# Inverse roots of the norms moved from GpSimd to ScalarE in an eight-core perceiver layer

## The chip, the cores and the metric

The kernel runs on the 8 cores of one Trainium2 chip, each core on its own 4 of the 32 batch rows, with no exchange between them. The time is in microseconds on the device, that of the slowest core. Before the change the median of 3 runs is 312.15 us (311.26 to 312.35). The engines are called as in the profile: PE is TensorE (PEld its weight loads), DVE is VectorE, ACT is ScalarE, POOL is GpSimd, SP is SyncE.

## The reference

One perceiver layer, cut to what matters here:

```python
x = x + xattn(layernorm(x), ctx, ...)   # grouped-query attention, rms_norm on q, k and k_ctx
x = x + scan(layernorm(x), ...)         # selective scan
x = x + ffn(layernorm(x), ...)          # self-attention, then 16 experts (top 6) and a shared one

def rms_norm(x, w, eps=1e-6):
    var = jnp.mean(jnp.square(x), axis=-1, keepdims=True)
    return x * jax.lax.rsqrt(var + eps) * w
def _layernorm(x, axis=-1, eps=1e-05):
    m = jnp.mean(x, axis=axis, keepdims=True)
    v = jnp.var(x, axis=axis, keepdims=True)
    return (x - m) / jnp.sqrt(v + eps)
```

x is (32, 64, 256), the context (32, 128, 256), all float32. Each norm needs the inverse root of a mean square or a variance: one value per token (and per head in cross-attention).

## The kernel before

Each core has 256 tokens, two tiles of 128, and the program is four blocks one behind the other, with all engines meeting between them: cross-attention (names `xa_`), the scan (`ss_`, its inputs `si_`), self-attention (`sa_`) and the experts (`me_`). Each engine has one instruction stream written out by hand; semaphores order them against each other, and nothing is scheduled by a planner.

**Weights.** 53 pieces of up to 128x1024 pass through a ring of 12 slots. SP loads each (`load`), ACT rounds it to its high part (`round`, L110), and DVE or POOL makes the low part as raw minus high (`rest`, L115). A matmul of the accurate kind takes three passes over the parts.

**Cross-attention.** A prologue (projections of steps 0 and 1) is followed by `run(s)` for 8 steps, each one group of 4 query heads on one tile. While step s does its softmax, the projections of step s + 2 are made (s = 0 to 5). For a projection, DVE applies the rotation (L525 to L528, into `xa_t`), ACT squares the heads with a sum (L397, into `xa_ss`), copies the context values (L412) and copies the turned queries to `xa_QT` (L422). POOL's `norms(s)` then adds the two halves of the rotation (L684 for the four query heads, L693 for the key), makes `var` by an addition (L673) and `rs` by a power of -0.5 (L675), and scales (L679, into `xa_qn`); first for the four query heads (128x4), then for the key and the two context keys (128x3). PE turns `xa_qn` (L785, L792) one step later. In the prologue POOL also makes the layer norm's deviation of tile 1 (`deviation(1)`, L661 and L663) between `norms(0)` and `norms(1)`, and DVE's order there is: rotation of step 1, low part of the second context tile (L501), normalisation of tile 1 (L512), copy of the turned keys (L555), context keys times weight (L540), rotation of the key, maxima (L564).

DVE's order in a step: reciprocals, rotation of step s + 2's queries (L525 to L528), a `rest` (L115; two in step 1, for instance), copy of turned probabilities (`xa_PT`, L592), context keys (L540), copy of turned keys (`xa_KT`, L555), low output (L602), rotation of the key, maxima (L564). ACT's: exponentials (L430), scaling (L436), `round`, copy to `xa_PT` (L456), squares and context values of step s + 2, `xa_QT`, high output (L468), square of the key, `round`. In steps 0, 1 and 2 POOL issues one software DMA for a table (L707) ahead of `norms(s + 2)`.

**Self-attention and experts** each begin with a norm over the whole 256-wide token. In self-attention POOL makes `sa_rr` (L1309, L1311), which DVE waits for (L1266), and then `sa_rstd` (L1312, L1314); PE meanwhile runs six matmuls on the identity (`keep_warm`, L134) and then turns `sa_xn` (L1365). In the experts ACT sums squares (L1459), POOL makes `me_rr` (L1572, L1574), DVE scales (L1497), PE turns (L1621).

## Time and profile before

| | |
|---|---|
| median of 3 runs | 312.15 us (311.26 to 312.35) |
| the profiled execution's own time | 312.29 us |
| its span, slowest core (core 2) | 310.1 us; the cores lie at 306.9 to 310.1 |
| PE busy, matmuls | 264.6 us (85%) |
| PE busy, weight loads | 242.4 us (78%) |
| DVE busy | 193.6 us (62%), 428 instructions |
| ACT busy | 175.0 us (56%), 542 instructions |
| POOL busy | 169.2 us (55%), 187 instructions |

The span runs from a core's first to its last instruction; the time of the run has 2.19 us around it. Busy shares are averages over four blocks with different limits, so they say little about any one of them. A row of the timeline gives start, duration, engine, line, operation, what is written and read, and in brackets how long the engine had stood idle and who ended that. Rows overlap by some 0.1 us where an engine begins one instruction while the last drains.

### The profile page before, as it was taken

The numbers are of one execution on the slowest core, as the hardware profiler recorded it, in microseconds if no ns is written. First come the engines' busy times: TensorE is split into PE (matmuls) and PEld (weight loads), VectorE is DVE, ScalarE is ACT, GpSimd is POOL, SyncE is SP. The second block draws the span as 40 slices with busy tenths as digits, with TensorE's granted clock in tenths as the row PEclk, the third lists the DMA queues.
The fourth block names the chain that finished last, engine by engine and source line by source line (L and its number), as shares of the span: only waits on it lengthen the run. The fifth ranks groups of instructions, "written<-read, shape, count | busy, mean of one in ns | idle before, by whom it ended". The sixth has DMA issues, their size and how long they took to land. (4 is left out here: it accounts for less than half of the span.)

```text
span 310.1 us, 5566 instructions; the slowest of 8 cores (306.9 to 310.1 us)
## 1 busy us (share of the span) xinstructions
PE 264.6 (85%) x1922; PEld 242.4 (78%) x1922; DVE 193.6 (62%) x428; ACT 175.0 (56%) x542; POOL 169.2 (55%) x187
## 2 busy tenths in 40 slices
PE   4696998899897895856858899999998699999995
PEld 4474877698786784645638799999998699999994
DVE  3576777776776448997995344443444346767672
ACT  3455785786786386736510265555555256666631
POOL 3399586976787232546562056777665205444432
PEclk9869999999999599695665999999999999999999
DMA  5996742520252022000000020433343506654001
GB/s 148 307 321 236 171 144 69 188 70 1 68 201 71 0 70 70 0 2 0 0 0 2 0 70 2 138 118 104 101 101 104 154 0 159 190 168 149 2 0 36
DMA packets 9883, 28.97 MB, mean 93 GB/s; under 512 B 1184, under 2 KB 2592, under 8 KB 9632
## 3 DMA queue, kind: packets, MB, share of 16 engines
q1 hardware_dynamic: 9024, 26.16, 27.2%
q0 software_dynamic: 688, 2.39, 3.1%
q8 instruction: 16, 0.26, 0.4%
q14 instruction: 11, 0.09, 0.1%
q10 hardware_dynamic: 144, 0.07, 0.1%
HBM read 29.13 MB, written 0.26 MB: 95 GB/s over the span
## 5 line engine op out<-in xcount | busy, mean ns | idle before, releaser
L115 POOL TENSOR_TENSOR w_low<-w_raw,w_high 128x1024 fp32r<-128x1024 f32 (+1 forms) x23 | 51.4, 2236 | 14.7 <-ACT w_high L110 13.7
L110 ACT ACTIVATE w_high<-w_raw 128x1024 fp32r<-128x1024 f32 (+1 forms) x53 | 50.2, 950 | 6.1 <-DMA w_raw<-w_attn_dram 6.1
L1578 POOL TENSOR_TENSOR me_HH<-me_hw,me_HH 128x256 fp32r<-128x256 f32 x25 | 22.2, 887 | 37.0 <-ACT me_HH L1480 36.9
L115 DVE TENSOR_TENSOR w_low<-w_raw,w_high 128x768 fp32r<-128x768 f32 (+1 forms) x30 | 38.3, 1279 | 6.3 <-ACT w_high L110 6.3
L126 PE MATMUL sa_J<-sa_HT,w_high 128*128 128x256 f32 x128 | 24.7, 291 | 0.8 <-DVE sa_HT L1273 0.8
L1317 POOL TENSOR_TENSOR sa_PR<-sa_PR,sa_rinv 128x256 f32<-128x256 f32 x16 | 9.8, 613 | 28.0 <-DVE sa_rinv L1250 28.0
L1101 PE MATMUL ss_Y<-ident,ss_cs 128*128 128x128 f32 x64 | 16.2, 405 | 8.8 <-POOL ss_cs L1068 8.8
L979 ACT ACTIVATE ss_decay<-si_dt,A 128x126 f32<-128x126 f32 x64 | 19.5, 386 | 7.5 <-POOL si_dt L263 4.7
L1068 POOL TENSOR_TENSOR ss_cs<-ss_cy 128x256 f32<-128x256 f32 x14 | 14.4, 1030 | 16.2 <-DVE ss_cy L1015 16.2
L1028 DVE TENSOR_TENSOR_SCAN ss_state<-ss_decay,ss_bx 128x512 f32<-128x512 f32 x16 | 21.7, 1354 | 2.1 <-POOL ss_bx L1057 2.1
L126 PE MATMUL me_ACC<-w_high,me_HH 128*128 128x256 f32 x100 | 22.2, 285 | 0.2
L1101 PEld LDWEIGHTS ss_Y<-ident,ss_cs 128*128 128x128 f32 x64 | 12.7, 282 | 11.5 <-POOL ss_cs L1068 11.3
L126 PE MATMUL xa_J<-w_high,xa_XT 128*128 128x256 f32 (+1 forms) x60 | 19.8, 382 | 1.3 <-DVE xa_XT L517 0.9
L1480 ACT ACTIVATE me_HH<-me_hw 128x256 fp32r<-128x256 f32 x25 | 10.5, 418 | 18.1 <-DVE me_hw L1545 17.7
L126 PEld LDWEIGHTS sa_J<-sa_HT,w_high 128*128 128x128 f32 x128 | 19.5, 189 | 1.0 <-DVE sa_HT L1273 1.0
L1207 ACT ACTIVATE sa_PR<-sa_S,sa_nmax 128x128 f32<-128x128 f32 x32 | 11.5, 363 | 14.2 <-DVE sa_nmax L1245 14.2
L126 PE MATMUL me_G<-me_HT,w_high 128*128 128x256 f32 x100 | 18.8, 281 | 0.4 <-ACT me_sg L1474 0.4
L126 PE MATMUL me_U<-me_HT,w_high 128*128 128x256 f32 x100 | 18.6, 279 | 0.0
L1545 DVE TENSOR_TENSOR me_hw<-me_C,me_hu 128x256 f32<-128x256 f32 x22 | 9.3, 425 | 14.4 <-PE me_C L1607 14.3
L126 PE MATMUL sa_J<-sa_HT,w_low 128*128 128x256 f32 x64 | 17.9, 280 | 0.0
L1245 DVE TENSOR_REDUCE sa_nmax<-sa_S 128x2 f32<-128x256 f32 x16 | 6.8, 425 | 17.6 <-PE sa_S L1349 17.6
L126 PEld LDWEIGHTS me_ACC<-w_high,me_HH 128*128 128x128 f32 x100 | 17.0, 188 | 0.9 <-POOL me_HH L1578 0.5
(248 smaller groups left out, 884.0 us busy)
## 6 DMA issues: line engine op xcount, KB each, us to landing
w_raw<-w_attn_dram SPq DMA_DIRECT2D x28, 512.0 KB, 5.2
w_raw<-w_moe_dram SPq DMA_DIRECT2D x25, 384.0 KB, 3.7
sel_e<-sel_e_dram POOLq DMA_DIRECT2D x1, 1408.0 KB, 6.2
sel_bc<-sel_bc_dram POOLq DMA_DIRECT2D x1, 768.0 KB, 8.0
xa_ctx_raw<-ctxT_dram SPq DMA_DIRECT2D x2, 256.0 KB, 8.9
plain<-plain_dram SPq DMA_DIRECT2D x1, 324.0 KB, 17.4
X<-x_dram SPq DMA_DIRECT2D x2, 128.0 KB, 6.7
xa_tab<-rope_norm_dram SPq DMA_DIRECT2D x1, 256.0 KB, 7.1
```

The source lines that it names most:

```text
L110: act.activation(self.part(HI, j), self.raw(j), ACT.Copy).then_inc(self.rounded, 1)
L115: engine.tensor_tensor(self.part(LO, j), self.raw(j), self.part(HI, j), ALU.subtract).then_inc(self.ready(j)[0], 1)
L126: last = pe.matmul(out, lhs(a), rhs(b), start=start and (a, b) == THREE[0], stop=stop and (a, b) == THREE[-1], **kw)
L979: last = act.activation(decay[q % DECAY_RING][:, m, :, 1:], inputs[t].dt[:, half, :].rearrange("p (b l) -> p b l", l=LEN)[:, :, 1:], ACT.E ...
L1028: dve.tensor_tensor_scan(state[q % RING][:].rearrange("p m t -> p (m t)"), decay[q % DECAY_RING][:].rearrange("p m b l -> p (m b l)"), bx[ ...
L1068: pool.tensor_tensor(cs[q % RING][:], cy[q % RING][:, 0:2, :], cy[q % RING][:, 2:4, :], ALU.add).then_inc(cs_full, 1)
L1101: mm = pe.matmul(Y[:, t, half, :], cs[q % RING][:, m, :], ident[:], start=False, stop=q % PER_HALF == PER_HALF - 1 and m == 1, skip_group_ ...
L1207: last = act.activation(PR[h % 2][:, t, :], S[h % 2][:, t * P:(t + 1) * P], ACT.Exp, bias=nmax[h % 2][:, t:t + 1], accum_out=rsum[h % 2][: ...
L1317: pool.tensor_tensor(PR[h % 2][:], PR[h % 2][:], rinv[h % 2][:, :, None].broadcast_to([P, NT, P]), ALU.mult).then_inc(pr_full, 1)
L1480: act.activation(HH[i % 2][:, HI], hw[i % 2][:], ACT.Copy).then_inc(hh_hi, 1)
L1545: dve.tensor_tensor(hw[i % 2][:], C[c_bank(i)][:, 0:TOKENS], hu[i % 2][:], ALU.mult).then_inc(hw_full, 1)
L1578: pool.tensor_tensor(HH[i % 2][:, LO], hw[i % 2][:], HH[i % 2][:, HI], ALU.subtract).then_inc(hh_full, 1)
```

## The change

The addition and the power on POOL become two activations on ACT: `Ln` of the sum with the small constant as bias, and `Exp` of -0.5 times that. In cross-attention `root` stands behind the squares of the query heads and behind the square of the key; `var` and `rs` are doubled, as ACT now writes them a step ahead of POOL's reading. POOL keeps the two additions of the rotation and the two scalings. In self-attention and the experts ACT does the same for the token norms. The layer norms of the first tile pair (L661, L663) and of the scan (L189, L191) stay on POOL.

```diff
         def project_q(s):
...
                 last.then_inc(J_act[bank], 1)
+                act.wait_ge(J_act[bank], n + 1)
+                root(s, 0, 0, 4)
+
+            def root(s, which, at, end):
+
+                n = 2 * s + which
+                act.activation(var[s % 2][:, at:end], ss[s % 2][:, at:end, 0], ACT.Ln, bias=eps[:, 0:1]).then_inc(var_full, 1)
+                act.wait_ge(var_full, n + 2)
+                act.activation(rs[s % 2][:, at:end], var[s % 2][:, at:end], ACT.Exp, scale=-0.5).then_inc(rs_full, 1)
...
                 square(s, 4, J[bank][:, 0:HD]).then_inc(J_act[bank], 1)
+                act.wait_ge(J_act[bank], n + 1)
+                root(s, 1, 4, 7)
...
             def norms(s):
-                def roots(n, at, end):
-
-                    pool.tensor_tensor(var[:, at:end], ss[s % 2][:, at:end, 0], eps[:, at:end], ALU.add).then_inc(var_full, 1)
-                    pool.wait_ge(var_full, n + 2)
-                    pool.tensor_tensor(rs[:, at:end], var[:, at:end], mhalf[:, at:end], ALU.pow).then_inc(rs_full, 1)
-                    pool.wait_ge(rs_full, n + 1)
...
-                pool.wait_ge(J_act[bank_q], n_q + 1)
-                roots(2 * s, 0, 4)
+                pool.wait_ge(rs_full, 2 * s + 1)
...
-                pool.wait_ge(J_act[bank], n + 1)
-                roots(2 * s + 1, 4, 7)
+                pool.wait_ge(rs_full, 2 * s + 2)
...
 # self-attention, ACT
+            act.wait_ge(var_full, 1)
+            act.wait_ge(mv_full, 1)
+            act.activation(rr[:], mv[:, :, 1], ACT.Ln, scale=1.0 + RMS_EPS, bias=rr_eps[:, 0:1]).then_inc(var_full, 1)
+            act.wait_ge(var_full, 2)
+            act.activation(rr[:], rr[:], ACT.Exp, scale=-0.5).then_inc(rr_full, 1)
+            act.activation(rstd[:], mv[:, :, 1], ACT.Ln, bias=ln_eps[:, 0:1]).then_inc(var_full, 1)
+            act.wait_ge(var_full, 3)
+            act.activation(rstd[:], rstd[:], ACT.Exp, scale=-0.5).then_inc(rstd_full, 1)
...
 # self-attention, POOL
-            pool.tensor_scalar(rr[:], mv[:, :, 1], 1.0 + RMS_EPS, RMS_EPS * LN_EPS, ALU.mult, ALU.add).then_inc(var_full, 1)
-            pool.wait_ge(var_full, 2)
-            pool.tensor_tensor(rr[:], rr[:], mhalf[:], ALU.pow).then_inc(rr_full, 1)
-            pool.tensor_tensor(rstd[:], mv[:, :, 1], ln_eps[:], ALU.add).then_inc(var_full, 1)
-            pool.wait_ge(var_full, 3)
-            pool.tensor_tensor(rstd[:], rstd[:], mhalf[:], ALU.pow).then_inc(rstd_full, 1)
...
 # experts, ACT
             last.then_inc(msq_full, 1)
+            act.wait_ge(cw_set, 1)
+            act.wait_ge(msq_full, 1)
+            act.activation(rr[:], msq[:], ACT.Ln, bias=eps[:, 0:1]).then_inc(rr_full, 1)
+            act.wait_ge(rr_full, 1)
+            act.activation(rr[:], rr[:], ACT.Exp, scale=-0.5).then_inc(rr_full, 1)
...
 # experts, POOL
-            pool.wait_ge(msq_full, 1)
-            pool.tensor_tensor(rr[:], msq[:], eps[:], ALU.add).then_inc(rr_full, 1)
-            pool.wait_ge(rr_full, 1)
-            pool.tensor_tensor(rr[:], rr[:], mhalf[:], ALU.pow).then_inc(rr_full, 1)
```

How the streams stand in one step of cross-attention. First POOL's instructions of one `norms` and the `rest` behind it, before:

```order
L684 TENSOR_TENSOR xa_t<-xa_t 128x512
L673 TENSOR_TENSOR xa_var<-xa_ss,xa_eps 128x4
L675 TENSOR_TENSOR xa_rs<-xa_var,xa_mhalf 128x4
L679 TENSOR_TENSOR xa_qn<-xa_t,xa_rs 128x512
L693 TENSOR_TENSOR xa_t<-xa_t 128x128
L673 TENSOR_TENSOR xa_var<-xa_ss,xa_eps 128x3
L675 TENSOR_TENSOR xa_rs<-xa_var,xa_mhalf 128x3
L679 TENSOR_TENSOR xa_qn<-xa_t,xa_rs 128x384
L115 TENSOR_TENSOR w_low<-w_raw,w_high 128x1024
```

and changed (L690, L685 and L698 are the L684, L679 and L693 of before):

```order
L690 TENSOR_TENSOR xa_t<-xa_t 128x512
L685 TENSOR_TENSOR xa_qn<-xa_t,xa_rs 128x512
L698 TENSOR_TENSOR xa_t<-xa_t 128x128
L685 TENSOR_TENSOR xa_qn<-xa_t,xa_rs 128x384
L115 TENSOR_TENSOR w_low<-w_raw,w_high 128x1024
```

Four small instructions are gone from each of the eight `norms`. On ACT, from the copy to `xa_PT` to the `round` that ends a step, before:

```order
L456 ACTIVATE xa_PT<-xa_T 128x512
L397 ACTIVATE xa_sq,xa_ss<-xa_J 128x128 x6
L412 ACTIVATE xa_VC<-xa_J 128x256
L422 ACTIVATE xa_QT<-xa_T 128x4x2x64
L468 ACTIVATE xa_OT<-xa_PO 128x2x4x64
L397 ACTIVATE xa_sq,xa_ss<-xa_J 128x128
L110 ACTIVATE w_high<-w_raw 128x1024
```

and changed (L398, L422, L434, L468 and L480 are L397, L412, L422, L456 and L468 of before):

```order
L468 ACTIVATE xa_PT<-xa_T 128x512
L398 ACTIVATE xa_sq,xa_ss<-xa_J 128x128 x4
L412 ACTIVATE xa_var<-xa_ss,xa_eps 128x4
L414 ACTIVATE xa_rs<-xa_var 128x4
L398 ACTIVATE xa_sq,xa_ss<-xa_J 128x128 x2
L422 ACTIVATE xa_VC<-xa_J 128x256
L434 ACTIVATE xa_QT<-xa_T 128x4x2x64
L480 ACTIVATE xa_OT<-xa_PO 128x2x4x64
L398 ACTIVATE xa_sq,xa_ss<-xa_J 128x128
L412 ACTIVATE xa_var<-xa_ss,xa_eps 128x3
L414 ACTIVATE xa_rs<-xa_var 128x3
L110 ACTIVATE w_high<-w_raw 128x1024
```

The first pair stands behind four squares and ahead of the two context squares, the context values and the queries' copy; the second behind the key's square and ahead of the `round` and the next step's exponentials. Over the whole program ACT has two table loads before and two now, at the same places.

## Rows read from the trace of the kernel before

**Rows 1.** The page's chain that ended last, its shares by line.
```profile
PE me_G L126 6%; PE me_U L126 6%; PE me_ACC L126 6%; PE me_C L1607 1%; PE me_C L1628 0%; ACT me_sqs L1459 0%; DVE me_XF L1500 0%; POOL me_HH L1578 0%; POOL me_rr L1574 0%; PE me_G L1621 0%; ACT me_HT L1463 0%; DVE me_hw L1545 0%; ACT me_HH L1480 0%; DVE X L1560 0%; DVE me_xn L1497 0%
```
**Rows 2.** Groups by line, POOL, cross-attention: count, busy us, mean ns, idle before.
```profile
L675 POOL TENSOR_TENSOR xa_rs<-xa_var,xa_mhalf 128x4 f32<-128x4 f32 (+1 forms) x16 | 15.9, 994 | 1.3
L679 POOL TENSOR_TENSOR xa_qn<-xa_t,xa_rs 128x512 f32<-128x512 f32 (+1 forms) x16 | 15.0, 939 | 1.3
...
L673 POOL TENSOR_TENSOR xa_var<-xa_ss,xa_eps 128x4 f32<-128x4 f32 (+1 forms) x16 | 6.8, 424 | 3.1 <-ACT xa_sq L397 3.1
```
**Rows 3.** Timeline, experts' start: start us, duration us, engine, line, instruction, idle before.
```profile
244.18 0.19 ACT L1459 ACTIVATION_READ_ACCUMULATOR me_sqs<-X 128x1 f32 x1
245.52 0.62 DVE L1497 TENSOR_SCALAR me_xn<-X,me_rr 128x256 f32<-128x256 f32 x2 [2.34 <-POOL me_rr L1574]
```
**Rows 4.** Timeline, self-attention's start, DVE and PE.
```profile
168.72 0.73 DVE L1266 TENSOR_SCALAR sa_xn<-X,sa_mv,sa_rr 128x256 f32<-128x256 f32 x2 [1.19 <-POOL sa_rr L1311]
...
167.91 1.49 PE L134 MATMUL sa_S<-ident 128*128 128x128 f32 x6
169.19 1.12 PE L1365 MATMUL sa_J<-ident,sa_xn 128*128 128x128 f32 x4
```
**Rows 5.** Timeline, cross-attention step 3, DVE.
```profile
67.85 0.41 DVE L528 TENSOR_TENSOR xa_t<-xa_J,xa_sinw 128x256 f32<-128x256 f32 x1
68.59 2.12 DVE L115 TENSOR_TENSOR w_low<-w_raw,w_high 128x1024 fp32r<-128x1024 f32 x1 [0.32 <-ACT w_high L110]
...
71.24 0.41 DVE L540 TENSOR_TENSOR xa_t<-xa_J,xa_tab 128x256 f32<-128x256 f32 x1
72.02 0.56 DVE L555 COPY xa_KT<-xa_T 128x384 f32<-128x384 f32 x1 [0.37 <-PE xa_T L794]
```
**Rows 6.** Timeline, the same step, POOL.
```profile
68.35 1.28 POOL L684 TENSOR_TENSOR xa_t<-xa_t 128x512 f32<-128x512 f32 x1
```
**Rows 7.** Timeline, the same step, ACT.
```profile
69.92 0.31 ACT L397 ACTIVATE xa_sq<-xa_J 128x128 f32<-128x128 f32 x1
...
70.42 0.44 ACT L412 ACTIVATE xa_VC<-xa_J 128x256 f32<-128x256 f32 x1
...
75.78 0.42 ACT L430 ACTIVATE xa_PR<-xa_S,xa_nmax 128x192 f32<-128x192 f32 x1 [0.87 <-DVE xa_nmax L564]
```
**Rows 8.** Timeline, step 2, DVE.
```profile
56.05 0.41 DVE L528 TENSOR_TENSOR xa_t<-xa_J,xa_sinw 128x256 f32<-128x256 f32 x1
56.79 2.66 DVE L115 TENSOR_TENSOR w_low<-w_raw,w_high 128x1024 fp32r<-128x1024 f32 x1 [0.33 <-ACT w_high L110]
```
**Rows 9.** Timeline, steps 1 and 2, POOL.
```profile
44.13 1.28 POOL L684 TENSOR_TENSOR xa_t<-xa_t 128x512 f32<-128x512 f32 x1
...
56.41 0.64 POOL L707 DMA_DIRECT2D sel_e<-sel_e_dram  x1
57.07 1.29 POOL L684 TENSOR_TENSOR xa_t<-xa_t 128x512 f32<-128x512 f32 x1
```
**Rows 10.** Timeline, cross-attention's prologue, all engines.
```profile
22.35 1.14 DVE L501 TENSOR_TENSOR xa_CT<-xa_ctx_raw,xa_CT 128x512 fp32r<-128x512 f32 x1
...
23.98 0.42 ACT L412 ACTIVATE xa_VC<-xa_J 128x256 f32<-128x256 f32 x1
...
24.12 1.28 POOL L684 TENSOR_TENSOR xa_t<-xa_t 128x512 f32<-128x512 f32 x1
24.20 1.35 DVE L512 TENSOR_SCALAR xa_xn<-X,xa_mv,xa_rstd 128x256 f32<-128x256 f32 x1 [0.72 <-POOL xa_rstd L663]
...
25.94 0.41 DVE L540 TENSOR_TENSOR xa_t<-xa_J,xa_tab 128x256 f32<-128x256 f32 x1
...
28.59 0.41 ACT L430 ACTIVATE xa_PR<-xa_S,xa_nmax 128x192 f32<-128x192 f32 x1
```
**Rows 11.** Timeline, small activations: without, then with, a per-partition bias.
```profile
117.22 0.22 ACT L495 ACTIVATE A<-plain 128x32 f32<-128x32 f32 x1
...
249.33 0.27 ACT L1466 ACTIVATE me_prob<-me_C,me_top 128x16 f32<-128x16 f32 x1 [1.93 <-DVE me_top L1512]
```

More of the change, by code:

```diff
@@ L1137, in self_attention @@
         ident, ident_r, mask_r, ln1 = (tables[n] for n in ("ident", "ident_r", "smask_r", "ln1"))
-        scrap, mhalf = sb("scrap", [P, 1]), sb("mhalf", [P, NT])
+        scrap, rr_eps = sb("scrap", [P, 1]), sb("rr_eps", [P, NT])
         ln_eps = sb("ln_eps", [P, NT])
```

12 lines of the change are left out of this document (6 added, 6 removed).

## The prediction

> **What bounds the kernel now.** I read the chain of waits first. It goes back only to the start of the experts, since all engines meet between blocks. There it is the matmuls' from end to end, but for a thin beginning in which POOL's `me_rr` appears [rows 1]: so in the experts the root is on the path, once. For the other blocks the timeline by engine has to be followed. The groups by line give what the change takes from POOL in cross-attention: 16 powers of 0.99 us and 16 additions of 0.42 us, 22.7 us [rows 2]. That is a bound on nothing, as POOL stands idle in each step; the question is which of these 22.7 us somebody waits for.
>
> In steps 3 to 5 of cross-attention the path is mostly DVE's. Its `rest` takes 2.12 us (68.59 to 70.71) [rows 5]. POOL's sum of the rotation, L684, began ahead of it and ran to 69.63 [rows 6], so `rest` stood still for 1.04 us and then took 1.08. The two exclude each other here: DVE reading two SBUF tensors and POOL reading SBUF. The copy to `xa_PT` follows, then PE turns the keys, which DVE's copy to `xa_KT` waits for (0.37 us) [rows 5], and ACT waits 0.87 us for the maxima before its exponentials [rows 7].
>
> **The price of a root on ACT.** The trace has no `Ln` or `Exp` on 128x4. The nearest rows are 0.22 us for an activation on 128x32 without a bias operand and 0.27 us for one on 128x16 with one [rows 11]; I take 0.27 for `Ln` and 0.22 for `Exp`. Each waits for the engine's own write before. That wait has no row; it lies between nothing and the 0.09 us in which POOL's L684 follows DVE's L528 (68.26 to 68.35) [rows 5, 6], and I take 0.04. A pair is 0.57 us, between 0.44 and 0.72.
>
> The page "ScalarE: Activation LUTs" of the Trainium skill, section "What ACT_TABLE_LOAD costs", has 0.28 us for an activation with such a bias and 0.19 for one without: an estimate of 0.55 with the same waits, which changes the sum by under 0.1 us.
>
> **Experts.** The squares' sum ends at 244.37 and DVE begins at 245.52 [rows 3], 1.15 us in which POOL wakes, adds and takes the power. With the pair and 0.04 to DVE it is 0.61: a gain of **0.54** (0.39 to 0.71). PE's warm-up matmuls are over by then (DVE's work is what PE waits for), and all behind them is the chain, so the gain stays.
>
> **Self-attention.** DVE would get `sa_rr` about as much earlier as there. But its first half of `sa_xn` ends at about 169.1, and the warm-up matmuls, six records of some 0.25 us, hold PE until about 169.2, when the turning begins [rows 4]. PE is late next. I take **0.05**; both ends are 0 and 0.6, the latter if the warm-ups run at the higher of TensorE's two clocks there.
>
> **Cross-attention, steps 3 to 5 and 0.** L684 starts 0.09 us behind DVE's L528, so POOL is already waiting for DVE there; that it is free earlier starts nothing earlier, and `rest` remains at 2.12. Gain 0.
>
> **Steps 1 and 2.** In step 2 L528 ends at 56.46, but L684 begins at 57.07 only [rows 8, 9], as POOL first issues a software DMA, 56.41 to 57.05, which itself stands behind the key's roots. `rest` began at 56.79 and takes 2.66. L684's 1.29 is its usual length although `rest` had begun 0.28 ahead of it; so the pair of ports was not `rest`'s by then, and I read the DMA's issue as what held it. With the key's power and addition gone (about 1 us, by the means of [rows 2]), POOL is as much ahead, the issue ends by about 56.0, and L684 starts at 56.55, 0.52 earlier. `rest` then is as in step 3: it ends **0.52** earlier. Step 1 has the same order, L684 at 44.13 behind its DMA [rows 9]; again **0.52**. Bounds: 0 and 0.6 each.
>
> The page "SBUF — State Buffer", section "Who interferes with whom", says that a `tensor_tensor` on DVE takes only the shared pair's read interface while descriptor writing needs the write interface. By that rule the issue couldn't hold `rest`, these two terms would fall out, and the time would be about 310.4. The unstretched 1.29 speaks against it.
>
> **The prologue.** Before, POOL's chain is the late one: roots and scaling of step 0, then `deviation(1)`, then L684 of step 1 at 24.12 to 25.40. DVE's L501 takes 1.14 beside it, L512 waits 0.72 for the deviation and then stands until L684 is through, ending at 25.55; the keys' copy follows it at once, and the first exponentials come at 28.59 [rows 10]. With two pairs of small instructions gone (about 2 us), scaling and deviation are done before the rotation of step 1 ends (about 22.4, where L501 begins). L684 can then begin behind that rotation or behind L501, at 22.5 to 23.5, end at 23.8 to 24.8, and L512 0.15 later, as now. The keys' copy gains 0.55 to 1.5 us. ACT puts the other limit: its context values of step 1 end at 24.40, with one root ahead of them at 24.97, and L540, which needs them, stood at 25.94 [rows 10], so it can gain 0.97 at most; the maxima come behind both. I take **1.1** for the start of step 0, between 0.55 and 1.5.
>
> **What hides the roots on ACT.** A root of the queries delays the context values: 70.42 + 0.44 = 70.86 becomes 71.43, and L540 needs them. L540 stood at 71.24, ending at 71.65, and the next on DVE, the copy to `xa_KT`, began at 72.02 [rows 5, 7]. So 0.72 us of a root are free there. The key's root delays `round` and the exponentials, which have 0.87 [rows 7]. At 0.57 both cover it, at the upper bound of 0.72 just so; what is beyond 0.72 is paid in each of six steps. Behind the root in ACT's queue are also the queries' copy and the high output, which PE, not ACT, sets.
>
> **The sum.** 1.1 + 0.52 + 0.52 + 0.05 + 0.54 = 2.73 us. The profiled execution took 312.29, so 309.56; that execution is 0.14 above the median of the runs shown, and against the median it is **309.4 us**. The lower ends give 0.55 + 0 + 0 + 0 + 0.39 = 0.94 (311.2), the upper ends 1.5 + 1.2 + 0.6 + 0.71 = 4.0 (308.1).
>
> **The rivals.**
> *A: only part of it arrives.* The prologue's gain is used up by PE (scores and the turning of tile 1 stand behind the projection of step 1), or the steps' gain is, because the DMA's issue was not what held `rest`. One of them missing gives 310.5. For it: `rest` is held by a cause that I only infer. Chance 0.17.
>
> *B: nothing but the experts' gain.* 311.6, the same within 0.5%, which is about what a measurement of this kernel can tell from no change. For it: PE is 85% busy and may simply wait elsewhere. Against: in steps 1 to 5 its keys' turning waits for DVE. Chance 0.15.
>
> *C, slower: the scaling gets ahead of `rest`.* Free of its power, POOL's scaling L679 (0.94 us) [rows 2] comes right behind the root. If the root is ready before L684 ends at 69.63, POOL can go on without a gap, and `rest` waits 0.94 us more in each of six steps: 5.6 - 2.7 = 2.9 us lost, 315.1. It decides at 69.63: the fifth square begins at 69.92 [rows 7], the root could not end before about 70.4, and `rest` has the ports from 69.63 to 70.71. So 0.8 us speak against it. Chance 0.06.
>
> The same page of the Trainium skill says "Issue order, not op shape, decides who blocks", by which C turns on just these 0.8 us; the 1.04 and 1.08 us of step 3 [rows 5, 6] agree with it.
>
> *D: a root costs more than its cover.* At 1.2 us a pair, 0.5 x 6 would eat the gain; no row comes near, and the order of instructions has no table load more. Chance 0.02.
>
> **How the numbers follow.** The forecast, 309.4, has 0.60, of which some lies lower, where the warm-ups of self-attention are over early. Faster by over 0.5% (below 310.6) are the forecast and two thirds of A, and a little of B: 0.74. The same: the rest of A and B, 0.19. Slower: C and part of D, 0.07. The range is 308.2 to 311.6: it takes in the upper ends but for the last tenths, A and B, and leaves out C and D.
>
> **What would show it.** POOL has 38 instructions fewer (about 149) and ACT 38 more (about 580), with no third table load. `Ln` and `Exp` are together 0.5 us without gap. The first exponentials stand near 27.5 instead of 28.59. `rest` of step 2 takes about 2.1 and not 2.66, and the steps from then on keep their distance. DVE's first `me_xn` follows the squares' sum by 0.6 us. In self-attention the turning follows the warm-ups, not DVE. I am wrong if exponentials stand idle less than 0.2 us for the maxima (ACT has become the bound), if DVE's L540 ends after the keys are turned, or if `rest` exceeds 2.2 us in steps 3 to 5 (POOL has moved in front).

## The result and the profile after

The changed kernel takes **308.78 us** (median of 4 runs, 308.36 to 309.8) against 312.21 us of the kernel before, run beside it (311.26 to 312.35): a ratio of **0.990** with a 95% interval of 0.988 to 0.992, 3.4 us faster. The forecast was 309.4 us. The medians here and below leave out executions in a slower state, in which the cores of one die show a lower clock.

The profiled execution took 308.54 us; its slowest core is core 5, with a span of 306.3 us (before: core 2, 310.1 us). From the page of the changed kernel, the busy time of each engine:

```profile
PE 263.1 (86%) x1922; PEld 240.7 (79%) x1922; DVE 193.2 (63%) x428; ACT 184.5 (60%) x580; POOL 144.1 (47%) x149
```

POOL has 38 instructions fewer and ACT 38 more, as the diff says. The busy time of no engine shows the gain; the timeline has to be followed from stage to stage. Its rows for core 5 of the changed kernel in the prologue and in steps 1 and 2 (columns as in the rows ahead of the prediction):

```profile
22.84 0.68 DVE L514 TENSOR_TENSOR xa_CT<-xa_ctx_raw,xa_CT 128x512 fp32r<-128x512 f32 x1
23.00 1.65 POOL L690 TENSOR_TENSOR xa_t<-xa_t 128x512 f32<-128x512 f32 x1 [0.77 <-DVE xa_t L541]
23.43 1.36 DVE L525 TENSOR_SCALAR xa_xn<-X,xa_mv,xa_rstd 128x256 f32<-128x256 f32 x1
...
23.88 0.22 ACT L398 ACTIVATION_READ_ACCUMULATOR xa_sq<-xa_J 128x1 f32 x1
24.13 0.30 ACT L412 ACTIVATE xa_var<-xa_ss,xa_eps 128x4 f32<-128x4 f32 x1
24.46 0.21 ACT L414 ACTIVATE xa_rs<-xa_var 128x4 f32<-128x4 f32 x1
24.57 0.26 ACT L398 ACTIVATE xa_sq<-xa_J 128x128 f32<-128x128 f32 x1
24.72 0.54 DVE L568 COPY xa_KT<-xa_T 128x384 f32<-128x384 f32 x1
...
25.36 0.56 PE L809 MATMUL xa_S<-xa_KT,xa_QT 128*128 128x192 f32 x2 [0.23 <-issue]
...
27.56 0.38 ACT L394 ACTIVATE xa_XT<-xa_J 128x256 fp32r<-128x256 f32 x1 [1.28 <-PE xa_J L725]
27.84 0.41 ACT L442 ACTIVATE xa_PR<-xa_S,xa_nmax 128x192 f32<-128x192 f32 x1
...
54.10 0.60 POOL L711 DMA_DIRECT2D sel_e<-sel_e_dram  x1
55.23 1.27 POOL L690 TENSOR_TENSOR xa_t<-xa_t 128x512 f32<-128x512 f32 x1 [0.53 <-DVE xa_t L541]
55.50 2.08 DVE L115 TENSOR_TENSOR w_low<-w_raw,w_high 128x1024 fp32r<-128x1024 f32 x1 [0.36 <-ACT w_high L110]
```

and two of core 2 of the kernel before, in the prologue:

```profile
25.47 0.55 DVE L555 COPY xa_KT<-xa_T 128x384 f32<-128x384 f32 x1
...
26.12 0.56 PE L805 MATMUL xa_S<-xa_KT,xa_QT 128*128 128x192 f32 x2 [1.49 <-issue]
```

- **Prologue** [rows 10]: DVE's normalisation of the second tile (L525, before L512) had waited 0.72 us for POOL's deviation; now it follows DVE's own L514 at once. L514 takes 0.68 us where it took 1.14. L525 still takes 1.36 us and ends 0.14 us behind POOL's rotation sum (L690, 23.00 to 24.65), which is the one that came forward. The keys' copy behind it starts 3.15 us behind the second rotation (which starts at 21.57 here, at 21.07 before) where it was 4.40. That is the whole gain of 1.25 us: PE's scores follow the keys' copy, PE's turning of the second tile follows the scores, and ACT copies that tile (L394) just ahead of its first exponentials.
- **The root on ACT** is the pair of rows at 24.13 and 24.46. A square follows the last one's accumulator row by a start-to-start distance of 0.09 or 0.10 us elsewhere; here it starts 0.69 us behind that row, so a root delays ACT's queue by 0.59 us.
- **Step 2** [rows 8, 9]: POOL has issued the table (L711) 1.1 us ahead of its rotation sum (L690), so the sum starts 0.27 us ahead of DVE's `rest` and not 0.28 behind it; `rest` takes 2.08 us where it took 2.66. In both kernels `rest` ends 1.08 or 1.09 us behind the end of that sum.

The same core in the step in which DVE makes the skip diagonals (L587), s = 4:

```profile
84.68 0.83 POOL L685 TENSOR_TENSOR xa_qn<-xa_t,xa_rs 128x384 f32<-128x384 f32 x1
85.46 2.39 POOL L115 TENSOR_TENSOR w_low<-w_raw,w_high 128x1024 fp32r<-128x1024 f32 x1
85.47 2.66 DVE L587 TENSOR_SCALAR diag<-ident,plain 128x128 f32<-128x128 f32 x2
88.05 0.21 DVE L572 RECIPROCAL xa_rinv<-xa_rsum 128x2 f32<-128x2 f32 x2
89.09 0.66 PE L818 MATMUL xa_T<-ident,xa_PR 128*128 128x128 f32 x4 [1.65 <-ACT xa_PR L448]
...
90.72 1.26 DVE L115 TENSOR_TENSOR w_low<-w_raw,w_high 128x1024 fp32r<-128x1024 f32 x1 [1.20 <-ACT w_high L110]
```

and core 5 of the kernel before there:

```profile
87.41 0.47 DVE L574 TENSOR_SCALAR diag<-ident,plain 128x128 f32<-128x128 f32 x2
...
88.53 2.39 POOL L115 TENSOR_TENSOR w_low<-w_raw,w_high 128x1024 fp32r<-128x1024 f32 x1
```

This is a loss that the change brings. POOL is through with the key's root and scaling earlier, so its own `rest` (L115) begins 0.01 us ahead of the diagonals, where it used to begin 1.12 us behind them. The two `tensor_scalar` take 2.66 us in place of 0.47 (the first 2.47, the second 0.27), the reciprocals behind them are late, ACT's scaling waits for those, and PE for ACT (1.65 us idle). The next `rest` on DVE finds POOL's sum all but done (it ends at 90.89) and takes 1.26 us in place of 2.1, which gives 0.85 us of it back.

Self-attention's and the experts' beginning, core 5 of the changed kernel:

```profile
164.25 1.58 PE L134 MATMUL sa_S<-ident 128*128 128x128 f32 x12 [1.03 <-PEq L924]
165.95 0.73 DVE L1280 TENSOR_SCALAR sa_xn<-X,sa_mv,sa_rr 128x256 f32<-128x256 f32 x2 [0.66 <-ACT sa_rr L1221]
166.42 0.76 PE L1369 MATMUL sa_J<-ident,sa_xn 128*128 128x128 f32 x4 [0.59 <-DVE sa_xn L1280]
...
241.05 0.19 ACT L1463 ACTIVATION_READ_ACCUMULATOR me_sqs<-X 128x1 f32 x1
...
241.89 0.61 DVE L1506 TENSOR_SCALAR me_xn<-X,me_rr 128x256 f32<-128x256 f32 x2 [1.84 <-ACT me_rr L1469]
```

In the experts DVE follows the squares' sum by 0.65 us (241.24 to 241.89) where it was 1.15 [rows 3]. In self-attention the warm-ups (L134) here end at 165.83, so the turning waits for DVE (0.59 us), not for the warm-ups as it did on core 2 before [rows 4]. The row of the warm-ups there begins at its window's edge: all twelve records took 2.90 us, from 166.50 on, with the granted clock at 0.50. Here they take 1.58 us at 1.00.

The last stage that differs is the end of cross-attention. The windows of core 2 of the kernel before, its slowest, with the granted clock of PE as the third number from the end:

```profile
100.00:103.00 3.00, 1.33 (x9) 0.89 (x9) 1.71 (x6) 2.84 (x7) 2.73 (x3) 0.86 0.00 0
103.00:106.00 3.00, 3.00 (x11) 2.53 (x12) 1.53 (x3) 0.60 (x1) 0.00 (x0) 0.50 0.00 0
106.00:109.00 3.00, 3.00 (x11) 2.64 (x11) 0.56 (x1) 0.41 (x1) 0.00 (x0) 0.51 0.00 0
```

and of core 5 of the changed kernel, its slowest:

```profile
100.00:103.00 3.00, 2.10 (x12) 1.56 (x11) 1.88 (x3) 2.17 (x4) 0.75 (x2) 0.87 0.00 0
103.00:106.00 3.00, 3.00 (x12) 2.56 (x11) 0.82 (x2) 0.00 (x0) 0.00 (x0) 0.56 0.00 0
106.00:109.00 3.00, 3.00 (x24) 2.97 (x23) 1.62 (x3) 2.66 (x8) 0.77 (x1) 1.00 0.04 8
```

Read as a mix of the two levels (1.2 and 2.4 GHz), the clock is at the lower one for over 6 us in the one and for some 3.4 us in the other. On four of the changed kernel's eight cores (0, 2, 3, 6) it stays at 1.00 there, and so it does on two of the kernel before (0, 4).

Put together, slowest core against slowest core. Each figure is the distance between the starts of two rows of the timeline; a step runs from the `rest` of `run(s)` on DVE to that of the next step:

| stretch | before, core 2 | after, core 5 | difference | forecast |
|---|---|---|---|---|
| to DVE's rotation of the second query (arrival of inputs) | 21.07 | 21.57 | +0.50 | |
| from there to the first exponentials | 7.52 | 6.27 | -1.25 | -1.1 |
| to the first `rest` of `run(0)`, and step 0 | 15.27 | 15.28 | 0 | 0 |
| step 1, step 2 | 12.93, 11.80 | 12.38, 11.24 | -1.11 | -1.04 |
| step 3 | 11.27 | 11.23 | -0.04 | 0 |
| steps 4 and 5 (with the diagonals) | 11.27, 11.25 | 12.75, 10.40 | **+0.63** | 0 |
| last `rest` to the residual (clock) | 16.71 | 15.72 | -0.99 | 0 |
| residual to self-attention's statistics (scan) | 47.41 | 47.41 | 0 | 0 |
| statistics to `sa_xn` | 2.22 | 1.70 | -0.52 | -0.54 |
| `sa_xn` to the experts' last square | 75.16 | 74.79 | -0.37 | +0.49 |
| squares to `me_xn` | 1.64 | 1.15 | -0.49 | -0.54 |
| to the end of DVE's last sum | 61.75 | 61.78 | 0 | 0 |

The differences add to -3.6 us, and the spans differ by 3.8; the other 0.2 lie behind DVE's last sum, where the output leaves (2.84 us before, 2.60 after). (The forecast for self-attention, 0.05 in all, is divided into what DVE gains and what PE's warm-ups keep.)

On all eight cores of both executions the stretches are the same within 0.05 us, but for five, in which cores differ from one another: the arrival of inputs (18.3 to 22.9 us over all the runs here); the stretch to the first exponentials in the kernel **before** (7.5 us on four cores, 7.85 on two, 9.5 and 9.8 on the other two; after: 6.27 or 6.28 on all eight); the stretch behind that, on core 4 of the kernel before alone (16.40 us for 15.28; its granted clock is 0.50 from 25 to 35 us); the end of cross-attention (14.12, 15.4 to 15.7, or 16.71); and `sa_xn` to the squares (74.8, or 75.15 on four cores of the kernel before). The time of a run is that of whichever core draws worst.

### The profile page after: what moved, and what is told of

Its sections match the earlier page's. It is cut to its first block and busy times, and to the rows that moved or that the text cites. A ratio compares the mean times of both kernels' runs of the same rounds, so it can differ in the third digit from the quotient of the medians.

```text
span 306.3 us, 5566 instructions; the slowest of 8 cores (302.8 to 306.3 us)
## 1 busy us (share of the span) xinstructions
PE 263.1 (86%) x1922; PEld 240.7 (79%) x1922; DVE 193.2 (63%) x428; ACT 184.5 (60%) x580; POOL 144.1 (47%) x149
## 3 DMA queue, kind: packets, MB, share of 16 engines
q0 software_dynamic: 688, 2.39, 3.4%
## 5 line engine op out<-in xcount | busy, mean ns | idle before, releaser
L115 POOL TENSOR_TENSOR w_low<-w_raw,w_high 128x1024 fp32r<-128x1024 f32 (+1 forms) x23 | 51.4, 2233 | 14.1 <-ACT w_high L110 13.1
L115 DVE TENSOR_TENSOR w_low<-w_raw,w_high 128x768 fp32r<-128x768 f32 (+1 forms) x30 | 36.3, 1213 | 8.2 <-ACT w_high L110 8.2
L1105 PE MATMUL ss_Y<-ident,ss_cs 128*128 128x128 f32 x64 | 17.2, 425 | 7.2 <-POOL ss_cs L1072 7.2
L1105 PEld LDWEIGHTS ss_Y<-ident,ss_cs 128*128 128x128 f32 x64 | 13.5, 300 | 10.1 <-POOL ss_cs L1072 9.9
L685 POOL TENSOR_TENSOR xa_qn<-xa_t,xa_rs 128x512 f32<-128x512 f32 (+1 forms) x16 | 14.9, 934 | 11.4 <-ACT xa_rs L414 9.7
L1211 ACT ACTIVATE sa_PR<-sa_S,sa_nmax 128x128 f32<-128x128 f32 x32 | 11.5, 364 | 14.1 <-DVE sa_nmax L1259 14.1
```

The lines of the kernel that those rows point to most:

```text
L115: engine.tensor_tensor(self.part(LO, j), self.raw(j), self.part(HI, j), ALU.subtract).then_inc(self.ready(j)[0], 1)
L685: return pool.tensor_tensor(qn[s % 2][:, heads, :], t1[s % 2][:, heads, :], rs[s % 2][:, heads, None].broadcast_to([P, heads.stop - heads. ...
L1105: mm = pe.matmul(Y[:, t, half, :], cs[q % RING][:, m, :], ident[:], start=False, stop=q % PER_HALF == PER_HALF - 1 and m == 1, skip_group_ ...
L1211: last = act.activation(PR[h % 2][:, t, :], S[h % 2][:, t * P:(t + 1) * P], ACT.Exp, bias=nmax[h % 2][:, t:t + 1], accum_out=rsum[h % 2][: ...
```

## The experiments

The table's stretches are read on all eight cores of each run; where one number is given, all eight agree within 0.05 us. A ratio is to the kernel before on the same chip, beside which each group ran; as the groups ran on different chips, ratios compare better between them than times.

**Cross-attention alone.** The kernel before, with the change's parts in cross-attention only; `sa_rr`, `sa_rstd` and `me_rr` stay with POOL.

```diff
+                root(s, 0, 0, 4)
...
+                root(s, 1, 4, 7)
...
-                roots(2 * s, 0, 4)
+                pool.wait_ge(rs_full, 2 * s + 1)
```

> Only the cross-attention's roots are on ScalarE; those of self-attention and experts stay on GpSimd. Theory 1 (terms add up, with a loss that the prediction did not have): the trace of the changed kernel shows the first exponentials 0.75 to 1.17 us earlier, the steps 1 and 2 shorter by 0.56 and 0.57, and the step in which VectorE makes the skip diagonals longer by a net 0.62, because GpSimd's remainder of a weight now runs at the same time; so 1.3 to 1.7 us are gained, 310.5 to 310.9 us, the two tensor_scalar of the diagonals take about 2.7 us together, and the step with them lasts about 12.7 us between two remainders on VectorE. Rival (the prediction's own sum, nothing lost there): 2.1 us are gained, 310.1 us, and the diagonals take 0.5 us as before.

309.76 us, ratio 0.992 (0.989 to 0.995): 2.7 us faster. The trace has the stretches of the changed kernel to the end of cross-attention, with the diagonals at 2.66 or 2.67 and the steps 4 and 5 at 12.74 and 10.40, and those of the kernel before behind it. So the loss at the diagonals is real, against the rival; but the gain is larger than Theory 1 summed, though its interval (1.7 to 3.6 us) reaches down to that. From the trace the stretches give 1.25 + 1.11 + 0.04 - 0.63 = 1.8 us. What Theory 1 left out is that the slow cores of the kernel before in the prologue (9.1 us and more) are gone; the experiment on the clock in the prologue, below, gives what they cost. That this makes up the difference is likely, but no run shows it alone.

**Self-attention and experts alone.** The counterpart.

```diff
+            act.activation(rr[:], mv[:, :, 1], ACT.Ln, scale=1.0 + RMS_EPS, bias=rr_eps[:, 0:1]).then_inc(var_full, 1)
...
+            act.activation(rr[:], msq[:], ACT.Ln, bias=eps[:, 0:1]).then_inc(rr_full, 1)
...
-            pool.tensor_tensor(rr[:], msq[:], eps[:], ALU.add).then_inc(rr_full, 1)
```

> Only the roots of self-attention and experts are on ScalarE; the cross-attention keeps GpSimd's addition and power. Theory 1 (as the trace of the changed kernel reads): self-attention gains 0.5 us or more, since VectorE normalises 0.66 us behind the aggregation where it was 1.18, and TensorE's turning follows it with 0.6 us of VectorE's idle time where it was 1.1; the experts gain 0.50; in all 1.0 to 1.3 us, 310.9 to 311.2 us. Rival (the prediction: TensorE's warm-ups are late next in self-attention, 0.05 there): 0.6 us are gained, 311.6 us.

311.67 us, ratio 0.997 (0.995 to 0.999): 0.9 us faster, between the two, with an interval that holds both. The trace has 1.70 and 1.15 us on all cores, as after. From `sa_xn` to the squares seven cores have 74.8 us and one 75.58, on which the warm-ups run at the lower clock and the turning stands behind them. So both theories hold, each on the cores with its clock: from the statistics to the squares it is 76.5 us after at the higher clock against 77.0 before (0.5 gained), and 77.3 against 77.4 at the lower (0.1 gained).

**The diagonals in another place.** The changed kernel, and as a control the kernel before, with

```diff
                 if s + 1 < XA_STEPS:
                     k_copy(s + 1)
+                if s == TILE0_LAST - 1:
+                    skip_diagonals()
                 dve.wait_ge(ot_hi, s + 1)
...
-                if s == TILE0_LAST - 1:
-                    skip_diagonals()
```

> The changed kernel, with the skip diagonals on VectorE moved within the same step from behind the maxima to behind the copy of the keys, where VectorE waits 0.94 us for ScalarE and GpSimd has nothing to do for 2.9 us. Theory 1 (the diagonals wait for GpSimd's remainder, and everything behind them on VectorE with them): the two take 0.5 to 0.6 us, that step lasts 11.3 us between two remainders where it was 12.75, the next remainder takes 2.1 us again where it was 1.26, and the time falls by about 0.6 us to 308.2. Rival (the step is long for another reason, ScalarE's roots in it for instance): the step stays near 12.7 us and the time within 0.2 us of 308.8.

> The kernel before, with the same move of the skip diagonals. Control of the run above. Theory 1: the diagonals did not collide there (0.47 us for two, and GpSimd's remainder began 1.1 us behind them), so the step keeps its 11.27 us and the time stays within 0.3 us of 312.2. Rival (the place behind the maxima is itself the cost, whoever makes the roots): 0.4 to 0.6 us are gained here too, 311.6 to 311.8 us.

On the changed kernel the diagonals take 0.47 us and the steps 4 and 5 take 11.24 and 11.22 us: 22.45 against 23.15, **0.70 us** less, on every core. Core 4 of that run:

```profile
81.20 0.47 DVE L587 TENSOR_SCALAR diag<-ident,plain 128x128 f32<-128x128 f32 x2
82.23 0.69 DVE L617 TENSOR_TENSOR xa_OT<-xa_PO,xa_OT 128x512 fp32r<-128x512 f32 x1 [0.55 <-ACT xa_OT L480]
...
84.84 2.39 POOL L115 TENSOR_TENSOR w_low<-w_raw,w_high 128x1024 fp32r<-128x1024 f32 x1
...
85.45 0.17 DVE L572 RECIPROCAL xa_rinv<-xa_rsum 128x2 f32<-128x2 f32 x1 [0.51 <-ACT xa_PR L442]
...
88.58 2.08 DVE L115 TENSOR_TENSOR w_low<-w_raw,w_high 128x1024 fp32r<-128x1024 f32 x1 [0.37 <-ACT w_high L110]
```

DVE still has 0.55 us to wait for ACT behind the diagonals, so they cost nothing there. The time is 308.27 us, ratio 0.987 (0.984 to 0.990) against 0.990 (0.988 to 0.992) of the changed kernel. The two intervals overlap; the trace is the evidence. In the control the steps keep 11.26 and 11.25 us and the time is 312.87 us, ratio 1.002 (1.000 to 1.004). (The diagonals take 0.77 us there, beside POOL's scaling, and DVE waits for ACT behind them too.) So the place behind the maxima cost nothing before: the loss is the meeting with POOL's `rest`, which the change brought about.

**The diagonals in another form**, at their old place:

```diff
-                    last = dve.tensor_scalar(tables["diag"][:, j, :], ident[:], tables["skip"][:, j:j + 1], None, ALU.mult)
+                    last = dve.tensor_tensor(tables["diag"][:, j, :], ident[:], tables["skip"][:, j:j + 1].broadcast_to([P, P]), ALU.mult)
```

> The changed kernel, with the skip diagonals made at the same place by tensor_tensor with the column broadcast, in place of tensor_scalar. Theory 1 (tensor_scalar is shut out for the whole of GpSimd's remainder, tensor_tensor is held as well, since VectorE's own remainder also takes 2.1 us beside one of GpSimd's instructions and 1.26 alone): the two take 2.4 to 2.9 us again, the step stays at 12.7 us and the time at 308.8. Rival (only the form with one tensor operand is shut out): the two take 0.5 to 0.9 us, the step lasts 11.3 to 11.7 us, and the time falls by 0.4 to 0.6 us. The Trainium skill, "SBUF — State Buffer", section "Who interferes with whom", says that an instruction of VectorE with two inputs in SBUF contends with one of GpSimd that reads there; by that it is theory 1.

On core 5:

```profile
85.22 2.53 POOL L115 TENSOR_TENSOR w_low<-w_raw,w_high 128x1024 fp32r<-128x1024 f32 x1
85.23 2.67 DVE L587 TENSOR_TENSOR diag<-ident,plain 128x128 f32<-128x128 f32 x2
```

Theory 1: the same 2.67 us, the same 12.75 us for step 4, and 309.3 us, ratio 0.991 (0.988 to 0.994). So a pair of instructions that takes 0.47 us elsewhere ends only behind an instruction of POOL that takes 2.4, in either form. The row merges the two, and inside it the forms differ, on all eight cores: of the `tensor_scalar` the first waits (2.47 us) and the second takes 0.27; of the `tensor_tensor` the first takes its 0.28 us, POOL's `rest` becomes 0.15 us longer (2.53 for 2.39), and the second waits (2.48 us). The Trainium skill's page "SBUF — State Buffer", section "Who interferes with whom", says of VectorE's two-port modes that the one that issues second waits for the whole instruction of the other; the run shows the same length of wait for `tensor_tensor`, of which the page says that it contends with reads by GpSimd.

**The table transfers later**, on the kernel before and on the changed one: POOL's three software DMAs are issued behind its `rest` of step 5.

```diff
-                if s < len(CONVERTED_TABLES):
-                    table, source = CONVERTED_TABLES[s]
-                    pool.dma_start(tables[table][:], d[source]).then_inc(tables["converted_in"], 16)
...
+                if s == TILE0_LAST:
+                    for table, source in CONVERTED_TABLES:
+                        pool.dma_start(tables[table][:], d[source]).then_inc(tables["converted_in"], 16)
```

> The kernel before, with GpSimd's three table transfers of the steps 0, 1 and 2 issued together in step 5, behind its remainder, where it has time; they are read in the scan alone. Theory (the prediction's cause for steps 1 and 2: the issue of 0.64 us makes GpSimd's rotation sum late, and VectorE's remainder waits for that sum): between the starts of VectorE's remainders step 1 lasts 12.4 us instead of 12.94 and step 2 11.25 instead of 11.81, the remainders take 3.2 for two and 2.1 instead of 3.8 and 2.65, and the time falls by 1.1 us from that of before, without any root being moved. Rival (GpSimd's roots themselves fill its steps 1 and 2): 12.9 and 11.8 us stay, and the time.

> The changed kernel, with the three table transfers of GpSimd issued in step 5, as in the run on the kernel before. Theory 1 (the roots' move and the tables' move remove the same 0.57 us in each of the steps 1 and 2, by taking GpSimd's work ahead of its rotation sum, so they don't add): the steps stay at 12.38 and 11.24 us and the time within 0.3 us of 308.8. Rival (the roots' move removes something else there): the steps fall to 11.9 and 10.7 us, and the time by 1.1.

On the kernel before, step 1 falls to 12.40 us and step 2 to 11.26 without a root moved, just what the change gives. Core 3 of that run in step 2, where DVE's `rest` took 2.66 us [rows 8]:

```profile
55.84 1.29 POOL L684 TENSOR_TENSOR xa_t<-xa_t 128x512 f32<-128x512 f32 x1
...
56.11 2.10 DVE L115 TENSOR_TENSOR w_low<-w_raw,w_high 128x1024 fp32r<-128x1024 f32 x1 [0.35 <-ACT w_high L110]
```

On the changed kernel the move changes neither step (12.35 to 12.38 and 11.22 to 11.24 us). The two moves thus remove the same 1.1 us, and it is the issue ahead of POOL's sum that cost them.

The first of these runs shows one thing more: whether the issue itself holds `rest` up. In step 6 POOL's three issues stand together, from 100.75 to 102.45 us on core 3, and DVE's `rest` of that step lies wholly beside them:

```profile
101.17 1.23 DVE L115 TENSOR_TENSOR w_low<-w_raw,w_high 128x1024 fp32r<-128x1024 f32 x1 [1.15 <-ACT w_high L110]
101.36 0.55 POOL L713 DMA_DIRECT2D smask_r<-smask_dram  x1
```

It takes 1.23 us on all eight cores, as long as in the kernel before, where no issue stands beside it (1.22 or 1.23). So the issue alone does not hold `rest`. What it does is to take 0.64 us of POOL, and the sum behind it comes late; `rest` then waits for the end of the sum. Why `rest`, which began 0.28 us ahead in [rows 8, 9], did not go first there is not shown.

The times are 311.10 us, ratio 0.997 (0.994 to 1.000), and 309.99 us, ratio 0.991 (0.988 to 0.994). Both gain less than was expected, because the end of cross-attention becomes longer: on cores whose clock stays up it takes 14.55 us in the first run (six cores) and 14.32 in the second (five), and 14.12 in every other run. The deviation of the scan's layer norm on POOL stands behind the three issues there, and DVE's normalisation waits for it: it starts 2.17 us behind `rest` in the first run and 1.94 in the second, 1.75 in the kernel before. In the first run the scan is also 0.3 and 1.1 us longer on two cores; why is not shown.

**Each root twice.** In the changed kernel's cross-attention, a second pair into tiles that nobody reads:

```diff
+                act.activation(var2[s % 2][:, at:end], ss[s % 2][:, at:end, 0], ACT.Ln, bias=eps[:, 0:1]).then_inc(var2_full, 1)
+                act.wait_ge(var2_full, n + 1)
+                act.activation(rs2[s % 2][:, at:end], var2[s % 2][:, at:end], ACT.Exp, scale=-0.5)
                 act.activation(var[s % 2][:, at:end], ss[s % 2][:, at:end, 0], ACT.Ln, bias=eps[:, 0:1]).then_inc(var_full, 1)
```

> The changed kernel, with each root of the cross-attention made twice on ScalarE, the first time into tiles that nobody reads: 0.59 us more for each of the 16, as the squares that follow a root started 0.59 later in the trace of the changed kernel. It measures how much of ScalarE's time is still covered. Theory 1 (the trace: in a step ScalarE waits for the maxima for 0.32 us where it was 0.88, and VectorE waits 0.2 us for the context values): about 0.6 us of every step's 1.18 lie on the path, the steps 0 to 5 last 11.7 to 12.1 us where they last 11.23, and the time is 3 to 5 us longer, 312 to 314. Rival (ScalarE has cover of 1.2 us or more a step, since VectorE's remainder is late next): the steps stay at 11.2 to 11.4, and the time within 1 us of 308.8.

The rival: 308.32 us, ratio 0.988 (0.984 to 0.991). The second pair holds ACT's queue for less than the first, 0.41 to 0.45 us and not 0.59, so a root costs 1.0 us here in all. The steps 1 to 4 last 12.39, 11.25, 11.25 and 12.76 us, 0.02 more; the steps 0 and 5 and the prologue 0.2, 0.2 and 0.1 more (on core 7 the prologue takes 0.5 more and step 0 no more). Core 0 in step 3:

```profile
66.37 2.11 DVE L115 TENSOR_TENSOR w_low<-w_raw,w_high 128x1024 fp32r<-128x1024 f32 x1 [0.35 <-ACT w_high L110]
...
69.66 0.42 DVE L558 TENSOR_TENSOR xa_t<-xa_J,xa_tab 128x256 f32<-128x256 f32 x1 [0.59 <-ACT xa_VC L427]
70.00 0.55 DVE L573 COPY xa_KT<-xa_T 128x384 f32<-128x384 f32 x1
70.64 0.60 ACT L485 ACTIVATE xa_OT<-xa_PO 128x512 fp32r<-128x512 f32 x1 [0.53 <-PE xa_PO L834]
71.28 0.69 DVE L620 TENSOR_TENSOR xa_OT<-xa_PO,xa_OT 128x512 fp32r<-128x512 f32 x1 [0.72 <-ACT xa_OT L485]
```

DVE waits 0.59 us for the context values where it waited 0.20, and its copy of the keys starts 3.63 us behind `rest`, not 3.38. But the next on DVE waits for the high output on ACT, and that one for PE (0.53 us). It starts 4.91 us behind `rest` against 4.88. So the late context values eat idle time of DVE. The other root, the key's, eats ACT's own idle time ahead of the exponentials: 0.88 us before, 0.31 in the changed kernel, none that the profile shows here. That cover is used up: the exponentials start 0.62 us behind the maxima's start, not 0.59.

**The clock at the end of cross-attention.** The changed kernel, with

```diff
+                if s == TILE0_LAST + 1:
+                    refill(pe, j_use["scan0"], J_act, J_dve)
+                    keep_warm(pe, scan_banks[0], ident, 6)
                 p_turn(s, 0)
...
                 if s == TILE0_LAST + 1:
-                    refill(pe, j_use["scan0"], J_act, J_dve)
                     first.turn(pe, scan_banks[0])
```

> The changed kernel, with six warm-up matmuls more on TensorE in step 6, in the 1.55 us in which it waits for ScalarE's scaled probabilities, into a bank that is free by then (the refill of that bank is moved up to them). Theory 1 (the last two steps cost 14.12 us from VectorE's last remainder to the residual where the granted clock stays at 1.00 in step 6, and 15.7 where it falls to 0.56 to 0.87 there, behind TensorE's idle time): the clock of step 6 stays at 1.00 on all cores, all eight show 14.1 us, and the time falls by 1.0 to 1.6 us, to 307.2 to 307.8. Rival (the fall comes from elsewhere, and TensorE's idle time is not what brings it): some of the cores still show 15.7 us, and the time stays within 0.3 us of 308.8.

Theory 1: 14.12 to 14.14 us on all eight cores, and **307.17 us**, ratio 0.985 (0.982 to 0.988), 1.6 us under the changed kernel. Core 5 of the run, to be held against the windows of core 5 above:

```profile
100.00:103.00 3.00, 2.20 (x15) 1.90 (x16) 2.42 (x4) 1.25 (x3) 0.03 (x1) 1.00 0.00 0
103.00:106.00 3.00, 3.00 (x22) 2.92 (x21) 1.85 (x4) 2.19 (x5) 0.29 (x1) 1.00 0.03 8
```

**The clock in the prologue.** The kernel before, with four warm-ups ahead of the first scores:

```diff
             project_kv(1)
+            keep_warm(pe, S[0].rearrange("p a n -> p (a n)"), ident, 4)
             scores(0)
```

> The kernel before, with four warm-ups of TensorE ahead of the first scores, where it waits 1.0 to 1.4 us for GpSimd's turned keys and queries. From VectorE's rotation of the second query to the first exponentials 7.5 us pass on most cores of the kernel before, and 7.8 to 9.8 on the others, whose clock is at 0.5 in the first scores; in the changed kernel 6.27 on every core. Theory 1 (the long ones are TensorE's clock, falling behind its idle time): 7.5 to 7.9 us on all eight, none above 8.5. Rival (the long ones come with the times at which weights and inputs land): some cores still show 9.2 or more. The time of the slowest core moves by 0 to 0.5 us either way, as another place decides it.

Theory 1 for the stretch: 7.51 to 7.52 us on three cores, 7.84 or 7.85 on five, none above. The 7.84 us is not the clock, which is 1.00 in the first scores of all eight. The last expectation missed in size: 311.23 us, ratio 0.995 (0.993 to 0.997), 1.5 us faster from four matmuls that compute nothing. Core 1 of the kernel before, whose stretch is 9.48 us, had

```profile
25.14 0.98 PE L805 MATMUL xa_S<-xa_KT,xa_QT 128*128 128x192 f32 x2 [1.42 <-issue]
```

and core 1 of this run

```profile
25.08 1.05 PE L134 MATMUL xa_S<-ident 128*128 128x128 f32 x8
26.73 0.56 PE L805 MATMUL xa_S<-xa_KT,xa_QT 128*128 128x192 f32 x2 [0.59 <-issue]
```

PE had stood idle for 1.42 us, and the first scores ran at half the speed (0.98 us for two, against 0.56), with the granted clock at 0.50. In the four kernels profiled here whose cross-attention keeps POOL's roots and has no such warm-ups, 9 of 32 cores took 9.1 us or more; on these nine the granted clock is 0.50 to 0.60 in the two us from the first scores on, and on the other 23 it is 1.00, though PE had stood as long on most of them (1.41 to 1.49 us). In the eight that have ACT's roots once, none of 64 did, all being at 6.3: PE stands idle for 0.22 to 0.26 us there, as the scores come earlier.

**Both moves together**, and with three warm-ups in place of six ahead of self-attention's turning (the second run only):

```diff
-            keep_warm(pe, S[1], ident, 6)
+            keep_warm(pe, S[1], ident, 3)
             for t in range(NT):
                 pe.wait_ge(xn_full, t + 1)
```

> The changed kernel with both moves: the skip diagonals behind the copy of the keys, and six warm-ups of TensorE in step 6. Theory 1 (two separate losses, which add): the step with the diagonals lasts 11.24 us instead of 12.75 and the next 11.22 instead of 10.40 (0.69 us together), all cores show 14.1 us at the end of cross-attention, and the time is 0.5 to 0.7 us below the 307.2 of the run with the warm-ups alone, 306.5 to 306.7. Rival (the idle time behind the diagonals held TensorE's clock history in a way that the warm-ups only mend with it): some cores fall to 15.7 us at the end of cross-attention, and the time stays at 307.2 or more.

> The run above, with three warm-ups of TensorE ahead of self-attention's turning instead of six. Theory 1 (the prediction: where the clock is still at 0.50 there, the warm-ups of 0.24 us end later than VectorE's normalised input, and the turning starts 1.00 us behind it instead of 0.47): on those cores the turning follows at 0.47, and from the normalised input to the experts' last square 75.1 us pass instead of 75.6; cores that show 74.8 keep it; the time falls by 0.3 to 0.5 us. Rival (the six matmuls are what raises the clock behind them): all cores stay at the low clock longer, 75.2 to 75.8 us, and the time is the same or 0.3 us longer.

The diagonals moved and the warm-ups of step 6 added give **307.06 us**, ratio 0.981 (0.979 to 0.983), the best of all, with the steps at 11.23 and 11.22 us and the end of cross-attention at 14.1 us on every core. Whether the further 0.5 us arrives in the time is not clear: the times differ by 0.1 us, the ratios (0.981 against 0.985) by 1.1, and the intervals overlap. The trace has the 0.70 us of the steps, but seven of the eight cores have 75.4 to 75.6 us in self-attention here, where four of that run had 74.8. With three warm-ups less the turning does follow DVE on all cores:

```profile
161.33 1.62 PE L134 MATMUL sa_S<-ident 128*128 128x128 f32 x6 [1.03 <-PEq L926]
163.50 1.11 PE L1371 MATMUL sa_J<-ident,sa_xn 128*128 128x128 f32 x4 [0.55 <-DVE sa_xn L1282]
```

but the turning (1.11 us, 0.76 at the higher clock) is at the lower clock on all eight, which have 75.1 to 75.8 us. Theory 1 is right on where the turning stands and the rival on the clock; the time is 307.21 us, ratio 0.983 (0.980 to 0.986), no gain.

## Why the prediction was right, and where it was not

- **The root's price.** 0.57 us was taken and 0.59 measured, `Ln` 0.30 and `Exp` 0.21 with their waits. On the experts' path a pair with its waits is 0.65 us where 0.61 was taken, and the gain 0.50 where 0.54.
- **Steps 1 and 2.** 0.52 each, measured 0.55 and 0.56. The way there was half right. The issue is what cost the time, as the run with the tables later shows, but not by holding `rest`, as the prediction inferred from one unstretched row: beside three issues `rest` takes its 1.23 us. The issue makes POOL's sum late, and `rest` ends 1.09 us behind the sum. So the prediction's step from there, that these two terms would fall out if the issue could not hold `rest`, was wrong too: it does not, and they stand.
- **The prologue.** 1.1 taken, 1.25 measured where the clock stays up. POOL's sum and the keys' copy came forward as described. The limit that ACT was to set did hold for the context keys, which gain 0.95 us (0.97 was the most) and wait 0.22 for ACT, but the first exponentials do not wait for them: they follow the scores and the turning, and these the keys' copy. What the sum did not have either is that a quarter of the cores of the kernel before lose another 1.5 us or more there to the lower clock, and that the earlier scores ended this on all 64 cores profiled.
- **Steps 3 to 5 failed**: "that it is free earlier starts nothing earlier ... Gain 0". This was checked for POOL's rotation sum alone, which does wait for DVE. POOL's `rest` behind the key's scaling waits for nobody (ACT's last `round` ended 0.66 us ahead of it); it came 1.1 us forward in relation to DVE, harmless in each step but the one in which the diagonals stand there. The loss is 0.63 us, and moving the diagonals returns 0.70.
- **Self-attention.** The term of 0.05 is the one of the lower clock, where 0.1 is measured; the profiled execution of the changed kernel had the higher clock on all eight cores, where it is 0.5. "The latter if the warm-ups run at the higher of TensorE's two clocks" was the condition, and the wrong side of it was taken as likeliest from one core. It was the wrong side for that execution: over the eight kernels profiled with ACT's root and six warm-ups there, 28 of 64 cores are at the lower clock.
- **The cover on ACT** was placed too low: 0.72 us of a root were said to be free and the rest to be paid in each of six steps. A second root, of 0.41 to 0.45 us, costs 0.02 us in each of the steps 1 to 4. The keys' copy behind the context values was held to be on the path; DVE's wait for the high output (0.94 us) stands behind it. At 1.0 us a root the whole of cross-attention is 0.55 us longer, so D, which has 3 us at 1.2, was priced too high; 1.2 itself was not tried.
- **The rivals.** A and B gave 310.5 and 311.6; A's losses came in neither of its places: PE did not use up the prologue's gain, and the steps' gain arrived although the issue was not what held `rest`. C did not come: in step 2 POOL's scaling starts at 57.63, behind the end of `rest` at 57.58 (core 5). But an instruction of POOL that comes ahead of one of DVE and holds it up is what happened, one instruction further on. By the starts of the rows it is not always the earlier one that holds the other: in [rows 8, 9] `rest` began 0.28 us ahead of the sum and waited for all of it, while in the changed kernel's prologue L514 began 0.16 us ahead of the sum, took 0.68 us, and the sum 1.65 for 1.28.
- **The sum.** The terms gave 2.73 us. Those that every core shows give 1.25 + 1.11 + 0.04 - 0.63 + 0.49 = 2.26, and self-attention 0.1 to 0.5. The 3.4 us of the measurement need the clock beside them: on the slowest cores 0.99 us at the end of cross-attention, and the slow prologues gone. The former looks like the luck of which cores draw it; in the kernels with nothing changed there, 21 of 32 cores fell with POOL's roots and 17 of 40 with ACT's, one execution each, and whether the change has a part in that is not shown. So that the number came so near is in part luck: a loss that was overlooked and a gain from the clock that was not counted stand against each other.

## What to carry to other kernels

When work is taken off an engine, follow every instruction behind it that waits for nobody: it moves forward as a whole and meets others at places where it never stood. One such meeting cost 0.63 us here, and moving two small instructions forward by 3.6 us within a step took it back. Where eight cores end as late as the slowest, look for stretches in which cores differ: warm-ups in a gap of PE of 1.5 us gave 1.6 us, about half as much as the change itself.
